# Layer 2's repeat of units as two nested loops, over units and over trips of four tiles

## The chip, the core and the metric

One core of one Trainium2 chip. The metric is the device time of the whole program in microseconds, lower is better; for the kernel before it is the median of three runs. The profile is one further execution of the same program, with its own time.

## What is computed

The reference is four graph attention layers with residuals on x (8192 x 128, float32) over one adjacency matrix (8192 x 8192, int32). Cut to what matters here:

```python
h = jnp.maximum(_layernorm(x), 0.0)           # before each layer; x = x + layer(h)
...
h = input @ W                                  # layer 2
e = leaky_relu((h @ a_src)[:, None] + (h @ a_dst)[None, :], 0.2)
valid = (adj > 0) & (h.sum(axis=1) != 0)[None, :]
att = where(valid, softmax(where(valid, e, -1e9), axis=1), 0.0)
L = valid.sum(axis=1)
attention = where(att >= 1e-4, att, 0.0) * L[:, None]
attention = where((att.max(axis=1) > 1e-4)[:, None], attention, 0.0)
return elu(h + attention @ h)
```

Layer 2 is the one that matters. It drops the attention weights below 1e-4. The other layers have no such threshold. The adjacency is drawn with an edge probability that falls with the numbers of both nodes, `clip(0.000976562 * w_i * w_j, 0, 1)` with `w` proportional to `(1 + i) ** -0.5` and scaled to mean 1, so the first rows have the most edges.

## The kernel before, in words

The 8192 nodes are 64 tiles of 128 (KT). A sweep takes one group of 4 tiles (512 rows of the attention) against all 64 tiles of columns; 16 groups make a layer, and four layers follow one another in layer 0 to 3. The adjacency is packed into bits in layer 0 and kept in SBUF. For each column tile DVE makes q (128 x 512) from a row, a column R and the unpacked mask in one instruction (L676), and TensorE multiplies q by the values of that tile, 128 x 129, in four blocks (L1047). The 129th column sums the denominator. What DVE, ACT and TensorE do for the outputs of one group (scaling, ELU, residual, statistics, transposes, projection for the next layer) is placed by hand at fixed tiles inside the next group's sweep (`finish`, `sweep`, `between`); SP issues the DMAs of rows in the same order.

Layer 2 first runs as if nothing were dropped. Then the kernel finds which tiles of rows (units) could hold a weight under the threshold. `smallest`, `logarithms` and `thresholds` (L790 to L820) work out for each row tau, the value that a column's s2 must reach for the weight to be kept, and compare it with the smallest s2 of all columns, `least`. A row with tau >= least gives its tile's number, 1 to 64; others give 0. The maximum over all rows, made by POOL (L485), is `found`; where some column is invalid it is 64. `units_known` writes `redo_units = max(found, 1)` as an integer (L824). DVE (L955), TensorE (L1122), ACT (L1371) and SP (L453) each load it into a register and loop over that many units, from unit 0 up. At least one unit is thus always computed again, with the weights under the threshold left out.

One unit, 128 rows against 64 column tiles, is worked out like this. DVE copies two columns (L828, L829), TensorE spreads them over the partitions (L1022), and ACT copies them into a row tile (L1341). The 64 tiles go in four chunks of 16. DVE unpacks a chunk for a whole group of rows with eight instructions (`planes`, L649), and two chunks have a buffer each. ACT takes the unit's 128 rows of it as bf16 (L1345). DVE compares with tau (`kept`, 16 instructions, L842) and then makes q (16 instructions, L850). TensorE counts the edges (L1105) and sums q times values (L1109). q has a ring of 16 tiles. The unpacking of the chunk after next is put between the comparisons and the q of a chunk. `outputs_of_unit` (DVE L854, ACT L1349) makes the 128 new rows and their projection for layer 3, and SP stores them over the first ones. Layer 3 starts when every engine has left the loop: DVE and TensorE wait at its end for the unit's projection.

Layer 3 starts with `start_of_layer` on DVE; its first `planes` are at L649 too.

Of the kernel before, what the change touches and what calls it, by code (L numbers as in the profile page):

```python
# [7 lines left out]
P = 128  # L8
F = 128
# [11 lines left out]
UNIT_RING = 16  # L21
# [17 lines left out]
UNIT_STEPS = KT + 12  # L39
# [13 lines left out]
RMAX = bass.bass_isa.ReduceOp.max  # L53

# [24 lines left out]
class Rows:  # L79


    def __init__(self, layer, value, unit=False):
# [4 lines left out]
        self.tiles = bass.ds(value, 1) if unit else slice(value * BLOCKS, (value + 1) * BLOCKS)  # L87
        self.to = REPROJECT if unit else layer + 1
        self.swept = None if unit else layer * GROUPS + value

        self.two = not unit and value == 0 and layer in ONE_SWEEP

        self.last = not unit and value == LAST and layer + 1 in ONE_SWEEP

    def tile(self, b):
        return self.tiles if self.unit else slice(self.value * BLOCKS + b, self.value * BLOCKS + b + 1)
# [48 lines left out]
def build(nc, x, adj, ws, avs, out):  # L145
# [10 lines left out]
    x3 = nc.dram_tensor("x_of_layer_3", (N, F), F32).ap()  # L156
# [5 lines left out]
    with ExitStack() as ctx:  # L162
# [11 lines left out]
        wh1 = sb("wh1", [P, KT, F + 1], F32)  # L174
# [14 lines left out]
        h_sum = sb("h_sum", [P, KT], F32)  # L189
# [5 lines left out]
        s = sb("s", [P, 2, KT], F32)  # L195
# [7 lines left out]
        m_late = sb("m_late", [P, BLOCKS], F32)  # L203
        factor = sb("factor", [P, BLOCKS], F32)
        early4 = sb("early4", [P, BLOCKS], F32)
# [11 lines left out]
        s1_of_2 = sb("s1_of_2", [P, KT], F32)  # L217
        s2_of_2 = sb("s2_of_2", [P, KT], F32)
        least = sb("least", [P, 2], F32)
        found = sb("found", [P, 2], F32)  # L220
        some_invalid = sb("some_invalid", [P, 1], F32)
        redo_units = sb("redo_units", [P, 1], I32)
        columns_2 = sb("columns_2", [P, 2], F32)
# [16 lines left out]
        def flat(t):  # L240
# [5 lines left out]
        wh = wh1[:, :, 0:F]  # L246
# [8 lines left out]
        wh_rows, number, valid = (after_layer_0[:, a:b] for a, b in ((0, F), (F, F + KT), (F + KT, F + 2 * KT)))  # L255
# [8 lines left out]
        mask_of_unit = flat(adj_int).bitcast(BF16).rearrange("p (t i) -> p t i", i=P)  # L264
        q_of_unit = flat(q)[:, 0:UNIT_RING * P].rearrange("p (n i) -> p n i", i=P)
        kept_of_unit = flat(q).bitcast(U8)[:, UNIT_RING * P * 4:UNIT_RING * P * 4 + N].rearrange(
            "p (t i) -> p t i", i=P)
# [5 lines left out]
        mean2_0, ve_0, rt_0, sd_0, rs_0, nm_0 = s2_of_2, den, t2, s1_of_2, recs, tau  # L273
# [67 lines left out]
        unit_row_ready = sem("unit_row_ready")  # L341
        unit_unpacked = sem("unit_unpacked")
# [23 lines left out]
        def _(sp):  # L366
# [20 lines left out]
            sources = [x, xs, xs, x3]  # L387
            targets = [xs, xs, x3, out]
# [56 lines left out]
            for k in range(LAYERS):  # L445
# [17 lines left out]
        def _(pool):  # L463
# [19 lines left out]
            for n, to in enumerate([scales(st)[0][:, :] for st in starts] + [found[:, 0:1], found[:, 1:2], S[:, :]]):  # L483
                pool.wait_ge(smax_ready, n + 1)
                nc.gpsimd.partition_all_reduce(to, smax[:, :], P, RMAX).then_inc(S_ready, 1)  # L485
                if n == LATE[1].n:
                    for t in range(KT):
                        nc.gpsimd.memset(number[:, t:t + 1], float(t + 1)).then_inc(numbered, 1)

        @block.vector  # L490
        def _(dve):
            steps = Steps(dve, dve_steps)
            redo = Steps(dve, unit_steps)

# [80 lines left out]
            def columns_of_2():  # L575
                steps.did(nc.vector.tensor_copy(s2_of_2[:, :], s[:, 1, :]))
                steps.did(nc.vector.tensor_copy(s1_of_2[:, :], s[:, 0, :]))
# [5 lines left out]
            def total_of_h(k):  # L583
                sums = h_sum[:, :] if k == 3 else h_sum[:, 0:GROUPS]
# [242 lines left out]
            def sweep_of_unit(u):  # L827
# [3 lines left out]
                def unpack_for_unit(c):  # L831
                    if c >= 2:
                        dve.wait_ge(unit_mask_ready, u.value * CHUNKS + (c - 1))
                    planes(bits[:, u.value // BLOCKS, c * JC:(c + 1) * JC, :], c % 2).then_inc(unit_unpacked, 1)

                unpack_for_unit(0)
                unpack_for_unit(1)
                dve.wait_ge(unit_row_ready, u.value + 1)
                for c in range(CHUNKS):
                    dve.wait_ge(unit_mask_ready, u.value * CHUNKS + (c + 1))  # L840
                    for t in range(c * JC, (c + 1) * JC):
                        redo.did(nc.vector.scalar_tensor_tensor(kept_of_unit[:, t, :], tau_of_unit, column(s2_of_2, t),  # L842
                                                                mask_of_unit[:, t, :], ALU.is_le, ALU.mult))
                    if c + 2 < CHUNKS:
                        unpack_for_unit(c + 2)
                    redo.settle()
                    for t in range(c * JC, (c + 1) * JC):
                        if t >= UNIT_RING:
                            dve.wait_ge(unit_q_used, u.value * KT + (t + 1 - UNIT_RING))
                        nc.vector.scalar_tensor_tensor(q_of_unit[:, t % UNIT_RING, :], r_of_unit, column(R, t),  # L850
                                                       kept_of_unit[:, t, :], ALU.max, ALU.mult)\
                            .then_inc(unit_q_ready, 1)

            def outputs_of_unit(u):  # L854
                dve.wait_ge(unit_q_used, u.value * KT + KT)
                counts = acc[0][:, 1, 0:1]
                nc.vector.scalar_tensor_tensor(rec4[:, 0:1], counts, 1.0 / MASK_VALUE, recs[:, u.tiles],
# [91 lines left out]
            for k in range(LAYERS):  # L949
# [3 lines left out]
                if k == 2:  # L953
                    units_known()
                    with dve.Fori(0, dve.value_load(redo_units[0:1, 0:1], min_val=1, max_val=KT)) as value:  # L955
                        u = Rows(2, value, unit=True)
                        redo.at(value * UNIT_STEPS)
                        sweep_of_unit(u)
# [5 lines left out]
        def _(pe):  # L964
# [136 lines left out]
            def sweep_of_unit(u):  # L1101
                for c in range(CHUNKS):
                    pe.wait_ge(unit_mask_ready, u.value * CHUNKS + (c + 1))
                    for t in range(c * JC, (c + 1) * JC):
                        nc.tensor.matmul(acc[0][:, 1, 0:1], mask_of_unit[:, t, :], validb[:, t:t + 1],  # L1105
                                         start=(t == 0), stop=(t == KT - 1))
                    for t in range(c * JC, (c + 1) * JC):
                        pe.wait_ge(unit_q_ready, u.value * KT + (t + 1))
                        nc.tensor.matmul(acc[0][:, 0, 0:F + 1], q_of_unit[:, t % UNIT_RING, :], vals[:, t, :],  # L1109
                                         start=(t == 0), stop=(t == KT - 1)).then_inc(unit_q_used, 1)  # L1110


            for k in range(LAYERS):
# [5 lines left out]
                if k == 2:  # L1119
                    pe.wait_ge(acc_free, 3 * GROUPS)  # L1120
                    pe.wait_ge(redo_known, 1)
                    with pe.Fori(0, pe.value_load(redo_units[0:1, 0:1], min_val=1, max_val=KT)) as value:  # L1122
# [3 lines left out]
                        sweep_of_unit(u)  # L1126
# [5 lines left out]
        def _(act):  # L1132
# [132 lines left out]
            def copy_wh(g):  # L1265
# [3 lines left out]
                if g.unit:  # L1269
                    nc.scalar.activation(wh[:, g.tiles, :], projected[:, 0, 0:1, 0:F], ACT.Copy)  # L1270
                    nc.scalar.activation(s[:, :, g.tiles].rearrange("p c b -> p b c"), projected[:, 0, 0:1, F:F + 2],
# [67 lines left out]
            def sweep_of_unit(u):  # L1339
                act.wait_ge(unit_row_done, u.value + 1)  # L1340
                nc.scalar.activation(rrow[:, 0, 0:2 * P], ps_bc[:, 0:2 * P], ACT.Copy).then_inc(unit_row_ready, 1)  # L1341
                for c in range(CHUNKS):
                    act.wait_ge(unit_unpacked, u.value * CHUNKS + (c + 1))
                    block_of_unit = (u.value + c * BLOCKS) % BLOCKS
                    nc.scalar.activation(mask_of_unit[:, c * JC:(c + 1) * JC, :],  # L1345
                                         mask[:, c % 2, :, bass.ds(block_of_unit * P, P)], ACT.Copy)\
                        .then_inc(unit_mask_ready, 1)
# [16 lines left out]
            for k in range(LAYERS):  # L1364
# [4 lines left out]
                if k == 2:  # L1369
                    act.wait_ge(redo_known, 1)  # L1370
                    with act.Fori(0, act.value_load(redo_units[0:1, 0:1], min_val=1, max_val=KT)) as value:  # L1371
                        u = Rows(2, value, unit=True)
                        sweep_of_unit(u)
# [24 lines left out]
```

## Time and profile before

| what | value |
|---|---|
| median of three runs (lowest, highest) | 4015.39 us (4013.88, 4015.58) |
| the profiled execution's own time | 4017.89 us |
| its span, first to last instruction | 4016.0 us |
| busy: PE, DVE, ACT, POOL | 3924.8, 3621.3, 1128.7, 10.2 us |
| mean granted TensorE clock | 0.991 |
| HBM read, written | 305.53 MB, 21.17 MB |

PE is TensorE, PEld its weight loads, which overlap it. A queue's name with q (PEldq, DVEq, ACTq, SPq) is an engine's sequencer, whose own instructions are not counted as busy. The clock of 1.00 in a stretch is full speed, 0.50 half of it.

### The profile page before, as it was taken

How to read it: one execution, taken by the hardware profiler on the slowest of the kernel's cores; microseconds unless marked ns; L12 is line 12 of the kernel's file. 1: busy time of each engine (PE TensorE's matmuls, PEld its weight loads, DVE VectorE, ACT ScalarE, POOL GpSimd, SP SyncE). 2: the span in 40 equal slices, each digit the busy share in tenths (PEclk: the TensorE clock that was granted, in tenths of full speed). 3: DMA queues.
4: the chain of work that ended last, by engine and by line, in shares of the span. 5: the costliest groups of instructions: out<-in, count | busy, mean ns of one | idle time of the engine just before them, and what ended most of it. 6: DMA issues, size and time to landing. Idle time of an engine off the chain costs nothing.

```text
span 4016.0 us, 88535 instructions
## 1 busy us (share of the span) xinstructions
PE 3924.8 (98%) x37901; PEld 3914.9 (97%) x37901; DVE 3621.3 (90%) x7914; ACT 1128.7 (28%) x2397; POOL 10.2 (0%) x98
## 2 busy tenths in 40 slices
PE   6999999999999999999999999999995999999999
PEld 6999999999999999999999999999995999999999
DVE  6888888888889999999998999999997999999998
ACT  6666666666641111111133111111112000000000
POOL 0000000000000000000000000000000000000000
PEclk9999999999999999999999999999997999999999
DMA  7787878787700000000001000000000000000000
GB/s 221 263 273 261 273 260 274 260 269 265 240 12 14 17 12 17 14 17 12 14 12 56 17 14 16 12 14 17 12 12 11 12 14 17 14 14 14 17 14 12
DMA packets 163146, 332.41 MB, mean 83 GB/s; under 512 B 12608, under 2 KB 87488, under 8 KB 162752
## 3 DMA queue, kind: packets, MB, share of 16 engines
q1 hardware_dynamic: 162752, 326.75, 24.8%
q8 instruction: 297, 4.87, 0.5%
q14 instruction: 97, 0.79, 0.1%
HBM read 305.53 MB, written 21.17 MB: 81 GB/s over the span
## 4 chain that ended last, share of the span: by engine, by line
PE 95%; DVE 2%; ACT 2%; issue 1%; POOL 0%; DVEq 0%; POOLq 0%; ACTq 0%
PE acc L1047 90%; PE ps_pack L983 2%; PE ps_wh L1065 1%; ACT vals L1219 1%; PE ps_wh L1059 1%; DVE q L676 0%; DVE q L842 0%; DVE q L850 0%; DVE vals L558 0%; DVE mask L649 0%; ACT adj_bf L1146 0%; DVE q L538 0%; PE acc L1109 0%; PE ps_bc L1022 0%; PE acc L1001 0%
## 5 line engine op out<-in xcount | busy, mean ns | idle before, releaser
L1047 PE MATMUL acc<-vals,q 128*128 128x129 f32 x32640 | 3731.2, 276 | 8.3 <-DVE q L676 8.3
L1047 PEld LDWEIGHTS acc<-vals,q 128*128 128x128 f32 x32640 | 3679.7, 192 | 9.9 <-issue 9.2
L676 DVE SCALAR_TENSOR_TENSOR q<-rrow,R,mask 128x512 f32<-128x512 f32 x3968 | 2840.6, 749 | 227.0 <-PE acc L1047 78.5
L1146 ACT ACTIVATE adj_bf<-adj_int,threshold 128x1024 bf16<-128x1024 int32 x512 | 584.2, 1143 | 119.5 <-PE ps_pack L983 79.0
L649 DVE TENSOR_SCALAR mask<-bits 128x512 uint16<-128x512 uint16 (+1 forms) x2080 | 444.5, 292 | 8.7 <-DMA rrow<-rows 4.6
L1230 ACT ACTIVATE xnew<-acc,rec 128x128 f32<-128x128 f32 x248 | 70.4, 365 | 899.3 <-DVE rec L707 802.9
L983 PEld LDWEIGHTS ps_pack<-packer,adj_bf 128*128 128x128 bf16 x4096 | 140.7, 96 | 8.1 <-ACT bits L1153 3.5
L983 PE MATMUL ps_pack<-packer,adj_bf 128*128 128x32 bf16 x4096 | 142.6, 176 | 4.3 <-ACT bits L1153 3.3
L1237 ACT ACTIVATE e<-xnew 128x512 f32<-128x512 f32 x48 | 30.3, 631 | 397.6 <-DVE xnew L737 314.2
L1250 ACT ACTIVATE e<-xnew,nm,rs 128x128 f32<-128x128 f32 x193 | 79.4, 481 | 216.9 <-DVE nm L530 216.9
L1245 ACT ACTIVATE sd<-ve 128x4 f32<-128x4 f32 (+1 forms) x49 | 9.9, 202 | 363.3 <-DVE ve L511 363.3
L1146 ACT ACTIVATION_READ_ACCUMULATOR adj_bf<-adj_int,threshold 128x1 f32 x512 | 97.6, 191 | 0.0
L737 DVE SCALAR_TENSOR_TENSOR xnew<-mean,none,xnew 128x128 f32<-128x128 f32 x192 | 66.3, 347 | 31.0 <-ACT xnew L1230 31.0
L1257 ACT ACTIVATE hT<-ps_wh 128x512 f32<-128x512 f32 x32 | 19.1, 597 | 244.7 <-PE ps_wh L1059 244.7
L1153 ACT ACTIVATE bits<-ps_pack 128x512 uint16<-128x512 f32 x64 | 38.2, 597 | 163.5 <-PE ps_pack L983 163.5
L676 DVE SCALAR_TENSOR_TENSOR q<-rrow,tau,mask 128x512 f32<-128x512 f32 x112 | 79.9, 748 | 3.3 <-PE acc L1047 1.6
L1274 ACT ACTIVATE wh<-ps_wh 128x512 f32<-128x512 f32 x48 | 28.7, 597 | 161.5 <-PE ps_wh L1065 161.5
L1261 ACT ACTIVATE hT<-ps_wh 128x128 f32<-128x128 f32 x65 | 17.1, 277 | 200.4 <-PE ps_wh L1059 200.4
L497 DVE BATCH_NORM_STATS2 stats<-xnew 128x6 f32<-128x128 f32 x193 | 56.2, 292 | 0.1
L1065 PE MATMUL ps_wh<-w_sb,hT 128*128 128x130 f32 x386 | 52.6, 280 | 1.8 <-ACT hT L1261 1.8
L518 DVE RECIPROCAL rs<-sd 128x4 f32<-128x4 f32 (+1 forms) x49 | 8.5, 174 | 50.3 <-ACT sd L1245 50.3
L1065 PEld LDWEIGHTS ps_wh<-w_sb,hT 128*128 128x128 f32 x386 | 48.1, 195 | 2.5 <-ACT hT L1261 2.5
(186 smaller groups left out, 853.6 us busy)
## 6 DMA issues: line engine op xcount, KB each, us to landing
adj_int<-in_adj_dram SPq DMA_DIRECT2D x512, 512.0 KB, 4.7
rrow<-rows SPq DMA_DIRECT2D x60, 256.0 KB, 3.2
x_between_layers<-xnew SPq DMA_DIRECT2D x32, 256.0 KB, 4.0
xin<-x_between_layers SPq DMA_DIRECT2D x32, 256.0 KB, 2.7
xin<-in_x_dram SPq DMA_DIRECT2D x16, 256.0 KB, 4.8
wh_of_layer<-wh SPq DMA_DIRECT2D x1, 4096.0 KB, 16.9
x_of_layer<-xnew SPq DMA_DIRECT2D x16, 256.0 KB, 2.3
xin<-x_of_layer SPq DMA_DIRECT2D x16, 256.0 KB, 2.7
```

Of the source, the lines that this page charges most:

```text
L497: st.did(nc.vector.bn_stats(stats[:, b, :], xnew[:, b, :]))
L649: last = nc.vector.tensor_scalar(mask_words[:, buf, :, b, :], words, amount, ONES, op, ALU.bitwise_and)
L676: nc.vector.scalar_tensor_tensor(q[:, j % RING, :], row, column(R_, t), mask[:, c % 2, j, :], ALU.max, ALU.mult).then_inc(q_ready, 1)
L737: last = nc.vector.scalar_tensor_tensor(o[:, b, :], mean[:, :], none4[:, b:b + 1], o[:, b, :], ALU.mult, ALU.add)
L983: last = nc.tensor.matmul(ps_pack[:, at:at + WORDS], adj_bf[:, i % BIN_RING, t * P:(t + 1) * P], packer[:, i % BLOCKS, :], start=(i == 0 a ...
L1047: last = nc.tensor.matmul(to, q[:, j % RING, b * P:(b + 1) * P], vals[:, t, :], start=first, stop=(t == KT - 1 or g.two and t == EARLY - 1 ...
L1059: last = nc.tensor.transpose(ps_tr[:, b * P:(b + 1) * P], h[:, b, :], ident[:, :])
L1065: last = nc.tensor.matmul(projected[:, b // 2, b % 2, :], hT[:, b, :], w_sb[:, g.layer + 1, :], start=True, stop=True)
L1146: nc.scalar.activation(adj_bf[:, n % BIN_RING, :], adj_int[:, n % ADJ_RING, :], ACT.Sign, bias=threshold[:, 0:1], accum_out=degree_parts[: ...
L1219: last = nc.scalar.activation(vals[:, t, :], wh1[:, t, :], ACT.Copy, scale=scales(st)[4][:, t:t + 1])
L1230: last = nc.scalar.activation(o[:, b, :], acc[g.parity][:, b // 2, at:at + F], ACT.Copy, scale=by[:, b:b + 1])
L1250: last = nc.scalar.activation(h[:, b, :], xnew[:, b, :], ACT.Relu, bias=nm[:, b:b + 1], scale=rs[:, b:b + 1])
```

## The change

The four-chunk sweep of a unit becomes an inner loop of trips, each over four tiles. A trip first copies what it needs of the dynamic tiles to fixed places: DVE s2, R and the validity (three instructions), ACT the values (128 x 516). DVE unpacks four tiles with eight instructions, ACT makes the mask, DVE compares four times and makes q four times, TensorE counts and sums, and DVE and ACT wait until TensorE has used the trip's q before the next trip. There is one buffer of everything. TensorE accumulates over a loop whose length is not known when it is built, so a product of zeros (`packer`, set to zero by POOL after layer 0) opens and another closes the sum.

Three counts are made now. `redo_counts[:, 0]` is max(found, 1), the units, as before. `redo_counts[:, 1]`, the trips of each unit, is min(max(found x 16, 1), 16). `redo_counts[:, 2]`, the shift to a spare 65th tile, is 64 where found is 0 and else 0. `found` at 0 gives one unit of one trip that writes to the spare tile of x3, wh1, s and h_sum. `found` at 1 or more gives all 16 trips for each unit, written where they were. The arrays grow by one tile for that, several small arrays move into space that is free after layer 0, and one ELU instruction on DVE is moved ahead of the wait for the exponential. The core of the diff:

```diff
-UNIT_RING = 16
+TRIP = 4
+TRIPS = KT // TRIP
...
-    x3 = nc.dram_tensor("x_of_layer_3", (N, F), F32).ap()
+    x3 = nc.dram_tensor("x_of_layer_3", (N + P, F), F32).ap()
-        wh1 = sb("wh1", [P, KT, F + 1], F32)
+        wh1 = sb("wh1", [P, KT + 1, F + 1], F32)
-        h_sum = sb("h_sum", [P, KT], F32)
+        h_sum = sb("h_sum", [P, KT + 1], F32)
-        s = sb("s", [P, 2, KT], F32)
+        s = sb("s", [P, 2, KT + 1], F32)
...
-                    units = sp.value_load(redo_units[0:1, 0:1], min_val=1, max_val=KT)
+                    units = sp.value_load(redo_counts[0:1, 0:1], min_val=1, max_val=KT)
+                    spare = sp.value_load(redo_counts[0:1, 2:3], min_val=0, max_val=KT)
...
-                        sp.dma_start(by_tile(x3)[u], xnew[:, 0, :]).then_inc(redo_stored, 16)
+                        sp.dma_start(by_tile(x3)[(u + spare) % (KT + 1)], xnew[:, 0, :]).then_inc(redo_stored, 16)
...
+                    pool.wait_ge(adj_packed, GROUPS * PIECES)
+                    nc.gpsimd.memset(packer[:, :, :], 0.0).then_inc(nothing_ready, 1)
...
-                nc.vector.tensor_scalar(redo_units[:, :], found[:, 1:2], 1.0, None, ALU.max).then_inc(redo_known, 1)
+                steps.did(nc.vector.tensor_scalar(redo_counts[:, 0:1], found[:, 1:2], 1.0, None, ALU.max))
+                steps.did(nc.vector.tensor_scalar(redo_counts[:, 2:3], found[:, 1:2], 0.0, float(KT), ALU.is_equal,
+                                                  ALU.mult))
+                steps(nc.vector.tensor_scalar(found[:, 1:2], found[:, 1:2], float(TRIPS), 1.0, ALU.mult, ALU.max))
+                nc.vector.tensor_scalar(redo_counts[:, 1:2], found[:, 1:2], float(TRIPS), None, ALU.min)\
+                    .then_inc(redo_known, 1)
...
+            def trip_of_unit(u, i):
+                p = u.value * TRIPS + i
+                tiles = bass.ds(i * TRIP, TRIP)
+                nc.vector.tensor_copy(s2_of_trip[:, :], s2_of_2[:, tiles])
+                nc.vector.tensor_copy(R_of_trip[:, :], R[:, tiles])
+                nc.vector.tensor_copy(validb_of_trip, validb[:, tiles])
+                for b in range(PLANES):
+                    op, amount = (ALU.logical_shift_left, 6 - b) if b <= 6 else (ALU.logical_shift_right, 1)
+                    last = nc.vector.tensor_scalar(mask_words[:, 0, 0:TRIP, b, :], bits[:, u.value // BLOCKS, tiles, :],
+                                                   amount, ONES, op, ALU.bitwise_and)
+                last.then_inc(unit_unpacked, 1)
                 dve.wait_ge(unit_row_ready, u.value + 1)
...
+                dve.wait_ge(unit_mask_ready, p + 1)
+                for t in range(TRIP):
+                    trip.did(nc.vector.scalar_tensor_tensor(kept_of_unit[:, t, :], tau_of_unit, column(s2_of_trip, t),
+                                                            mask_of_unit[:, t, :], ALU.is_le, ALU.mult))
+                trip.settle()
+                for t in range(TRIP):
+                    nc.vector.scalar_tensor_tensor(q_of_unit[:, t, :], r_of_unit, column(R_of_trip, t),
+                                                   kept_of_unit[:, t, :], ALU.max, ALU.mult).then_inc(unit_q_ready, 1)
+                dve.wait_ge(unit_q_used, p + 1)
...
+                dve.wait_ge(unit_elu_neg, u.value + 1)
+                redo(nc.vector.scalar_tensor_tensor(o[:, 0, :], o[:, 0, :], 0.0, xin[:, 0, :], ALU.max, ALU.add))
                 dve.wait_ge(unit_elu_exp, u.value + 1)
-                redo(nc.vector.scalar_tensor_tensor(o[:, 0, :], o[:, 0, :], 0.0, xin[:, 0, :], ALU.max, ALU.add))
...
+                    units = dve.value_load(redo_counts[0:1, 0:1], min_val=1, max_val=KT)
+                    trips = dve.value_load(redo_counts[0:1, 1:2], min_val=1, max_val=TRIPS)
+                    with dve.Fori(0, units) as value:
...
+                        rows_of_unit(u)
+                        with dve.Fori(0, trips) as i:
+                            trip.at((value * TRIPS + i) * TRIP)
+                            trip_of_unit(u, i)
...
+            def trip_of_unit(u, i):
+                p = u.value * TRIPS + i
+                pe.wait_ge(unit_mask_ready, p + 1)
+                for t in range(TRIP):
+                    nc.tensor.matmul(counts_of_unit, mask_of_unit[:, t, :], validb_of_trip[:, t:t + 1],
+                                     start=False, stop=False, skip_group_check=True)
+                for t in range(TRIP):
+                    pe.wait_ge(unit_q_ready, p * TRIP + (t + 1))
+                    last = nc.tensor.matmul(acc[0][:, 0, 0:F + 1], q_of_unit[:, t, :], vals_of_trip[:, t, :],
+                                            start=False, stop=False, skip_group_check=True)
+                last.then_inc(unit_q_used, 1)
...
+                    pe.wait_ge(nothing_ready, 1)
+                    units = pe.value_load(redo_counts[0:1, 0:1], min_val=1, max_val=KT)
+                    trips = pe.value_load(redo_counts[0:1, 1:2], min_val=1, max_val=TRIPS)
+                    with pe.Fori(0, units) as value:
                         u = Rows(2, value, unit=True)
+                        nc.tensor.matmul(acc[0][:, 0, 0:P], nothing, nothing, start=True, stop=False,
+                                         skip_group_check=True)
...
+                        with pe.Fori(0, trips) as i:
+                            trip_of_unit(u, i)
+                        nc.tensor.matmul(acc[0][:, 0, 0:P], nothing, nothing, start=False, stop=True,
+                                         skip_group_check=True).then_inc(unit_swept, 1)
...
+            def trip_of_unit(u, i):
+                p = u.value * TRIPS + i
+                nc.scalar.activation(vals_of_trip[:, :, :], vals[:, bass.ds(i * TRIP, TRIP), :], ACT.Copy)
+                act.wait_ge(unit_unpacked, p + 1)
+                block_of_unit = u.value % BLOCKS
+                nc.scalar.activation(mask_of_unit[:, :, :], mask[:, 0, 0:TRIP, bass.ds(block_of_unit * P, P)], ACT.Copy)\
+                    .then_inc(unit_mask_ready, 1)
+                act.wait_ge(unit_q_used, p + 1)
...
+                    units = act.value_load(redo_counts[0:1, 0:1], min_val=1, max_val=KT)
+                    trips = act.value_load(redo_counts[0:1, 1:2], min_val=1, max_val=TRIPS)
+                    spare = act.value_load(redo_counts[0:1, 2:3], min_val=0, max_val=KT)
+                    with act.Fori(0, units) as value:
+                        u = Rows(2, value, unit=True, into=(value + spare) % (KT + 1))
+                        rows_of_unit(u)
+                        with act.Fori(0, trips) as i:
+                            trip_of_unit(u, i)
                         outputs_of_unit(u)
```

## Rows read from the trace of the kernel before

**Rows 1.** The page's second part: busy tenths of each engine in 40 slices.

```profile
PE   6999999999999999999999999999995999999999
DVE  6888888888889999999998999999997999999998
```

**Rows 2.** Busy time by stretch: stretch, its length, then each engine's busy time (instructions), PEclk.

```profile
3034.90:3074.00 39.10, 22.57 (x192) 22.00 (x192) 37.11 (x145) 5.60 (x3) 0.00 (x0) 0.79 0.01 1
3074.00:3090.00 16.00, 3.87 (x14) 3.01 (x14) 7.51 (x35) 7.57 (x16) 0.35 (x1) 0.65 0.07 20
3090.00:3096.00 6.00, 6.00 (x29) 6.00 (x30) 6.00 (x10) 0.00 (x0) 0.00 (x0) 0.52 0.01 1
3096.00:3160.00 64.00, 64.00 (x576) 64.00 (x575) 63.86 (x128) 1.41 (x5) 0.00 (x0) 1.00 0.03 10
```

**Rows 3.** The tile adj_int in the repeat: line, operation, count, duration in ns, starts.

```profile
L842 DVE SCALAR_TENSOR_TENSOR q<-rrow,s_of,adj_int x64: 343/347/357, 3034.9 to 3067.5; 128x128 uint8<-128x128 f32 x64
```

**Rows 4.** Timeline, from layer 2's last tail to the start of layer 3: start, length, engine, line.

```profile
3022.13 0.17 DVE L503 TENSOR_TENSOR mean<-stats 128x4 f32<-128x4 f32 x1
3022.21 0.16 DVE L504 TENSOR_TENSOR ve<-stats 128x4 f32<-128x4 f32 x1
...
3026.76 0.15 DVE L828 COPY columns<-r 128x1 f32 x1 [1.14 <-issue]
3026.89 0.15 DVE L829 COPY columns<-tau 128x1 f32 x1
...
3031.53 1.06 PE L1022 MATMUL ps_bc<-ident,columns 128*128 128x128 f32 x4
3031.77 0.60 ACT L1274 ACTIVATE wh<-ps_wh 128x512 f32<-128x512 f32 x1 [2.19 <-PE ps_wh L1065]
3032.27 0.18 ACT L1276 ACTIVATE s<-ps_wh 128x8 f32<-128x8 f32 x1
3032.70 0.38 ACT L1341 ACTIVATE rrow<-ps_bc 128x256 f32<-128x256 f32 x1 [0.25 <-PE ps_bc L1022]
3032.97 3.70 ACT L1345 ACTIVATE adj_int<-mask 128x2048 bf16 x2
3034.91 4.29 DVE L842 SCALAR_TENSOR_TENSOR q<-rrow,s_of,adj_int 128x128 uint8<-128x128 f32 x16 [4.48 <-ACT adj_int L1345]
...
3039.12 1.70 DVE L649 TENSOR_SCALAR mask<-bits 128x512 uint16 x8
3040.73 4.29 DVE L850 SCALAR_TENSOR_TENSOR q<-rrow,R,q 128x128 f32<-128x128 f32 x16
3041.13 5.27 PEld L1109 LDWEIGHTS acc<-vals,q 128*128 128x128 f32 x32 [5.70 <-DVE q L850]
3041.13 5.46 PE L1109 MATMUL acc<-vals,q 128*128 128x129 f32 x32 [5.62 <-DVE q L850]
3041.26 1.91 ACT L1345 ACTIVATE adj_int<-mask 128x2048 bf16 x1 [4.58 <-DVE mask L649]
...
3049.13 1.71 DVE L649 TENSOR_SCALAR mask<-bits 128x512 uint16 x8
...
3051.00 1.91 ACT L1345 ACTIVATE adj_int<-mask 128x2048 bf16 x1 [7.83 <-DVE mask L649]
...
3059.76 4.43 PE L1109 MATMUL acc<-vals,q 128*128 128x129 f32 x32 [2.75 <-DVE q L850]
...
3068.38 5.48 PE L1109 MATMUL acc<-vals,q 128*128 128x129 f32 x32 [3.81 <-DVE q L850]
3073.99 0.16 DVE L857 SCALAR_TENSOR_TENSOR rec<-acc,recs 128x1 f32<-128x1 f32 x1 [1.74 <-PE acc L1109]
...
3083.04 0.17 ACT L1271 ACTIVATE s<-ps_wh 128x2 f32 x1
...
3083.43 1.71 DVE L649 TENSOR_SCALAR mask<-bits 128x512 uint16<-128x512 uint16 x8 [3.09 <-ACT s L1271]
```

**Rows 5.** The tile redo_units: the sequencers' loads of the count, duration in ns, start.

```profile
L1371 ACTq TENSOR_LOAD <-redo_units x1: 468/468/468, 3031.8 to 3031.8; - x1
```

**Rows 6.** DMA: the instruction queue (packets, MB), and an issue with its time to landing.

```profile
q8 instruction: 297, 4.87, 0.5%
...
adj_bf<-wh_of_layer SPq DMA_DIRECT2D x1, 64.0 KB, 1.9
```

More of the change, by code:

```diff
@@ L38 @@
 REPROJECT = 4
-UNIT_STEPS = KT + 12
+UNIT_STEPS = 12
 TINY = 2.0 ** -120
@@ L79, with __init__ @@
 class Rows:
-    def __init__(self, layer, value, unit=False):
+    def __init__(self, layer, value, unit=False, into=None):
         self.layer, self.value, self.unit = layer, value, unit
@@ L87, in __init__ @@
         self.tiles = bass.ds(value, 1) if unit else slice(value * BLOCKS, (value + 1) * BLOCKS)
+        self.into = bass.ds(into, 1) if unit and into is not None else self.tiles
         self.to = REPROJECT if unit else layer + 1
@@ L95, in tile @@
     def tile(self, b):
-        return self.tiles if self.unit else slice(self.value * BLOCKS + b, self.value * BLOCKS + b + 1)
+        return self.into if self.unit else slice(self.value * BLOCKS + b, self.value * BLOCKS + b + 1)
 class Steps:
@@ L254, in build @@
         after_layer_0 = flat(adj_bf).bitcast(F32)
-        wh_rows, number, valid = (after_layer_0[:, a:b] for a, b in ((0, F), (F, F + KT), (F + KT, F + 2 * KT)))
+        wh_rows, number, valid, s1_of_2, s2_of_2 = (
+            after_layer_0[:, a:b] for a, b in ((0, 128), (128, 192), (192, 256), (256, 320), (320, 384)))
+        s2_of_trip, R_of_trip, m_late, factor, early4, columns_2, least = (
+            after_layer_0[:, a:a + n] for a, n in ((384, 4), (388, 4), (392, 4), (396, 4), (400, 4), (404, 2), (406, 2)))
         rrow_late = after_layer_0[:, W:2 * W]
@@ L385, in _ @@
                 load_piece(0, i)
-            sources = [x, xs, xs, x3]
-            targets = [xs, xs, x3, out]
+            sources = [x, xs, xs, x3[0:N, :]]
+            targets = [xs, xs, x3[0:N, :], out]
             def load_rows(k, v):
@@ L493, in _ @@
             redo = Steps(dve, unit_steps)
+            trip = Steps(dve, trip_steps)
             def statistics(st, g, b):
@@ L825, in units_known, with rows_of_unit @@
+                nc.vector.tensor_scalar(redo_counts[:, 1:2], found[:, 1:2], float(TRIPS), None, ALU.min)\
+                    .then_inc(redo_known, 1)
                 dve.wait_ge(redo_known, 1)
-            def sweep_of_unit(u):
+            def rows_of_unit(u):
                 nc.vector.tensor_copy(columns_2[:, 0:1], r[:, u.tiles])
                 nc.vector.tensor_copy(columns_2[:, 1:2], tau[:, u.tiles]).then_inc(unit_columns, 1)
[L831 to L837, printed above, removed]
-                dve.wait_ge(unit_row_ready, u.value + 1)
[L839 to L852, printed above, removed]
@@ L854, in outputs_of_unit @@
             def outputs_of_unit(u):
-                dve.wait_ge(unit_q_used, u.value * KT + KT)
-                counts = acc[0][:, 1, 0:1]
-                nc.vector.scalar_tensor_tensor(rec4[:, 0:1], counts, 1.0 / MASK_VALUE, recs[:, u.tiles],
+                dve.wait_ge(unit_swept, u.value + 1)
+                nc.vector.scalar_tensor_tensor(rec4[:, 0:1], counts_of_unit, 1.0 / MASK_VALUE, recs[:, u.tiles],
                                                ALU.mult, ALU.mult).then_inc(unit_scale_ready, 1)
@@ L1269, in copy_wh @@
                 if g.unit:
-                    nc.scalar.activation(wh[:, g.tiles, :], projected[:, 0, 0:1, 0:F], ACT.Copy)
-                    nc.scalar.activation(s[:, :, g.tiles].rearrange("p c b -> p b c"), projected[:, 0, 0:1, F:F + 2],
+                    nc.scalar.activation(wh_and_spare[:, g.into, :], projected[:, 0, 0:1, 0:F], ACT.Copy)
+                    nc.scalar.activation(s[:, :, g.into].rearrange("p c b -> p b c"), projected[:, 0, 0:1, F:F + 2],
                                          ACT.Copy).then_inc(wh_ready[g.to], 1)
@@ L1337, in last_tail, with rows_of_unit @@
                     copy_wh(g)
-            def sweep_of_unit(u):
+            def rows_of_unit(u):
                 act.wait_ge(unit_row_done, u.value + 1)
                 nc.scalar.activation(rrow[:, 0, 0:2 * P], ps_bc[:, 0:2 * P], ACT.Copy).then_inc(unit_row_ready, 1)
[L1342 to L1347, printed above, removed]
+            def trip_of_unit(u, i):
[6 more added lines that the diff above has]
+                act.wait_ge(unit_q_used, p + 1)
             def outputs_of_unit(u):
```

51 lines of the change are left out of this document (17 added, 34 removed).

## The prediction

> **What bounds the kernel now.** I read the busy slices first. PE and DVE are at nine tenths nearly everywhere, and the one deep hollow after the start is the 31st slice, about 3012 to 3112 us [rows 1]. The change leaves every sweep outside that hollow alone: no instruction of L676 or L1047 is touched. So only the way from the end of layer 2 to the start of layer 3 can move the time, and it is a chain with nothing beside it: layer 3 cannot start before the repeat is over. The stretches inside it come second: between 3034.9 and 3074 DVE is busy 37.11 of 39.10 us [rows 2]. That is the old sweep of the repeated unit, and DVE bounds it, because two mask buffers and a ring of 16 keep ACT and TensorE beside it. Third, the comparisons' line: L842 ran 64 times [rows 3], so exactly one unit was repeated, at full length. That is what `found` = 0 and `found` = 1 give alike, and the trace cannot tell them apart. Last, the timeline of the hollow [rows 4]: the unit's columns are copied at 3026.76, its row tile is made at 3032.70, the comparisons begin at 3034.91, and the last sum is ready at 3073.99, where `outputs_of_unit` takes over.
>
> **Which count.** The new kernel tells them apart, and everything hangs on it: 0 gives one trip, 1 gives 16. I worked `found` out from the reference's own arithmetic on its inputs with seed 0, in double precision. In layer 2 the smallest s2 is -4.223. Row 2 of tile 0 has 212 edges and s1 = 4.154, its log denominator is 9.474, so its tau is 9.474 + ln(1e-4) - 4.154 = -3.890, which is 0.333 above the smallest s2. It is the only row with tau >= least; the next best is 2.686 below. Random relative errors of 0.001 and 0.01 put on every projection and output moved the 0.333 to 0.335 and 0.314, so the arithmetic's rounding does not decide it. None of row 2's own edges falls under its tau; the kernel's test is coarser than that, and it repeats the tile all the same. So `found` is 1, units 1, trips 16, shift 0: the full repeat, and nothing goes to the spare tile.
>
> **One trip, step by step.** Everything in a trip is in series, since it has one buffer of each thing and ends with a wait for TensorE.
> - Turn of the loop and register work, DVE: the trace has no branch taken. Low end 0.2 us: the unit loop's end, from the end of ACT's L1271 (3083.04 + 0.17) to DVE's next L649 at 3083.43 [rows 4]. High end 1.1: the idle 1.14 before L828, with a load in it. I take 0.5, nearer the low end because no load is in a turn.
> - Three copies of four columns: small instructions follow at 0.08 (L503 to L504) to 0.13 us (L828 to L829) [rows 4]. With dynamic addresses I take 0.13: 0.4, low end 0.2.
> - Eight unpackings of 128 words instead of 512: eight of 512 took 1.70 [rows 4], and eight small ones at 0.08 would take 0.6. I take 1.0.
> - Hand to ACT: L649 ended at 3040.82 and ACT's L1345 started at 3041.26, 0.43; the next time 3050.84 to 3051.00, 0.16. I take 0.3.
> - The mask of 128 x 512: ACT's copy of that size took 0.60 (L1274); low end 0.38 (L1341). ACT's copy of the values, 0.6 too, lies beside DVE's copies and unpackings (1.4) and costs nothing while these last longer.
> - Back to DVE 0.03 (3032.97 + 1.90 to 3034.91), then four comparisons: 16 took 4.29 with one of 0.347 [rows 3, 4], so one follows the other at 3.94 / 15 = 0.263, and four take 1.14. The wait for them 0.04.
> - q and TensorE: first q to first product 0.40 (3040.73 to 3041.13), four products of 5.46 / 16 = 0.34, or 4.43 / 16 = 0.28 as at 3059.76; then 0.13 to DVE (3068.38 + 5.48 to 3073.99). The counting is over by then. I take 0.40 + 1.37 + 0.13 = 1.90, low end 1.64.
>
> The sum is 0.5 + 0.4 + 1.0 + 0.3 + 0.6 + 0.03 + 1.14 + 0.04 + 1.90 = 5.9 us a trip. The low ends make 4.4, the high ends 7.4. The old sweep paid for the same 4 of 64 tiles about 39.1 / 16 = 2.4 us [rows 2]. TensorE's products cost 0.34 rather than 0.28 where it had stood idle for long (that stretch of L1109 against the third); with 1.6 us of work in 5.9 I count on the slow ones.
>
> A rule speaks for a shorter turn. The Trainium skill, page Advanced Engine Details and Errata, section Control Flow Timing, gives a compare-and-branch about 108 ns. No row here shows a taken one. By it alone, a trip estimated with that page's 0.11 for the turn would be 5.5 and the time about 6 us lower than the forecast below.
>
> **The way in.** ACT loads three counts instead of one. Its load starts at 3031.8 (0.47 by itself [rows 5]) and L1341 follows at 3032.70, so a load with what follows it costs 0.9, and two more are 1.8. The row tile is made at 3034.50. ACT's copy of the values comes next (+0.28, as 3032.70 to 3032.97), and the mask 0.50 after it (as 3031.77 to 3032.27), done at 3035.88; comparisons begin at 3035.91, against 3034.91 before. DVE's second load (0.9) and three small instructions (0.3), TensorE's second load and SP's second load lie beside group 15's transposes and projection, which hold TensorE until 3031.5; if that cover were gone they would cost at most 1.2. POOL's write of zeros comes in layer 1 and waits for packing that is over with layer 0; POOL idles there. SP issues the same transfers.
>
> **The way out.** Trip 0 ends 1.14 + 0.04 + 1.90 later, at 3038.99. Fifteen more make 88.6, and 0.3 goes to the closing product and the last branch: the sum is ready at 3127.9, against 3073.99: +53.9. The moved ELU instruction takes its 0.3 under the exponential: -0.3. The rest of the unit is as it was. Layer 3 began with TensorE at a clock of 0.52 for its first 6 us anyway and at 1.00 after [rows 2], so a longer slow stretch before it costs nothing more. The larger arrays and the moved small ones change no shape: nothing. The change is 15 p - 35.0 with p the trip: +53.6 at 5.9, +31 at 4.4, +76 at 7.4.
>
> The profiled execution would be 4017.9 + 53.6 = 4071.5. It stands 2.5 above the median of the runs, so the median becomes 4015.4 + 53.6 = **4069 us**, +1.3%.
>
> **Rivals.**
> - *One trip (faster).* If `found` is 0 on the chip, the sweep is over after one trip and the sum is ready at 3039.3: 34.7 less, and 0.3 less: 3980.4 us. For it: most draws of such inputs (I worked out three other seeds) have no row near the threshold, and the trace does not exclude it. Against: the 0.333 above. It decides where no row's tau reaches the smallest s2. Chance 0.11.
> - *The loop's turn fetches instructions.* A jump back may find its target gone, and the engine must fetch it. Instructions come in packets of 4.87 MB / 297 = 16.4 KB [rows 6], and no row times such a stall; the nearest is a transfer of 64 KB that landed after 1.9 us. One such fetch in each of 15 turns adds 28 us: 4097 us; one on DVE and one after it on ACT or TensorE, 4126. Against: a trip has some 30 instructions an engine. Chance 0.15. The Trainium skill, page Runtime: NRT & Kernel Launch, section Instruction fetch mechanics, has this rule: a branch taken to outside the two pages at hand stalls for a fetch; no run here shows it yet.
> - *The trip overlaps more than I say,* so that it comes near the old sweep's 2.4 us: 15 x 2.4 - 35 = +1, no change. For it there is only DVE's own work, 1.14 x 2 + 1.4 = 3.7, and that is already longer. Chance 0.02.
>
> **How the numbers follow.** The forecast has 0.72, with a range of its own of 4046 to 4091. With the fetch rival the range goes to 4112, which holds one fetch a turn on top of a somewhat longer trip. It leaves out the one-trip case and the worst of the fetches. A measurement of this kernel can tell 0.2%, 8 us, from no change. Faster has 0.11, the same 0.02, slower the forecast and the fetches, 0.87.
>
> **What would show it.** In the profile after: L649-like unpackings of 128 words eight for a trip, 128 in all, and 64 comparisons, if 16 trips ran; 8 and 4 if one did. One trip's period of 5.9 us, and comparisons starting near 3035.9. Idle DVE of some 2.5 us a trip, waiting for ACT (0.9) and TensorE (1.5). A gap over 1 us after each trip's last product would be the fetch. The prediction is wrong if four comparisons are all there is, or if the sweeps outside 3026 to 3140 have changed.

## The result and the profile after

The kernel after took 4074.97 us (median of four runs, 4074.35 to 4075.13), the kernel before 4015.32 us in the runs beside it: a ratio of 1.0149, 95% interval 1.0131 to 1.0167. The change costs 59.65 us; 53.6 were forecast.

The profiled execution of after took 4074.35 us with a span of 4072.6. The busy slices of after, answering to [rows 1]:

```profile
PE   6999999999999999999999999999974999999999
DVE  7888888888899999999989999999965999999998
```

The hollow is now two slices wide. Outside it no digit of PE has changed, and four of DVE's differ by one. The stretch of the trips, answering to the first of [rows 2] (stretch, length, busy time of PE, PEld, DVE, ACT, POOL, then PEclk):

```profile
3033.00:3130.00 97.00, 35.77 (x182) 30.09 (x183) 55.41 (x292) 18.91 (x30) 0.00 (x0) 0.50 0.00 0
```

DVE was busy 95% of the old sweep and is busy 57% of this one. TensorE's granted clock is 0.50 (1.2 GHz) over the whole stretch, where it was 0.79 on average before. The comparisons' line, answering to [rows 3] (count, duration in ns, first and last start):

```profile
L862 DVE SCALAR_TENSOR_TENSOR q<-rrow,adj_bf,adj_int x64: 343/345/352, 3032.6 to 3128.8; 128x128 uint8<-128x128 f32 x64
```

Sixty-four comparisons over 96 us: all 16 trips were run, so `found` was 1. The timeline of one trip and of the way out, answering to [rows 4]:

```profile
3039.01 1.14 DVE L862 SCALAR_TENSOR_TENSOR q<-rrow,adj_bf,adj_int 128x128 uint8<-128x128 f32 x4 [0.82 <-ACT adj_int L1378]
...
3040.18 1.14 DVE L866 SCALAR_TENSOR_TENSOR q<-rrow,adj_bf,q 128x128 f32<-128x128 f32 x4
...
3040.59 2.09 PE L1130 MATMUL acc<-adj_bf,q 128*128 128x129 f32 x8 [1.30 <-DVE q L866]
3043.12 0.17 DVE L851 COPY adj_bf<-adj_bf 128x4 f32 x1 [1.80 <-PE acc L1130]
3043.23 0.63 ACT L1375 ACTIVATE adj_bf<-vals 128x516 f32 x1 [4.25 <-PE acc L1130]
...
3043.65 0.91 DVE L856 TENSOR_SCALAR mask<-bits 128x128 uint16 x8
3044.71 0.63 ACT L1378 ACTIVATE adj_int<-mask 128x512 bf16 x1 [0.85 <-DVE mask L856]
3045.37 1.14 DVE L862 SCALAR_TENSOR_TENSOR q<-rrow,adj_bf,adj_int 128x128 uint8<-128x128 f32 x4 [0.82 <-ACT adj_int L1378]
...
3129.58 2.09 PE L1130 MATMUL acc<-adj_bf,q 128*128 128x129 f32 x8 [1.29 <-DVE q L866]
...
3132.05 0.16 DVE L872 SCALAR_TENSOR_TENSOR rec<-acc,recs 128x1 f32<-128x1 f32 x1 [1.74 <-PE acc L1155]
```

One trip goes from 3039.01 to 3045.37: 6.36 us from its first comparison to that of the next trip, which is called its period below. The work is nearly a series, each engine's row beginning where another's ends. Two overlaps are left: TensorE's products begin (3040.59) while DVE still makes q (3040.18 to 3041.32), and ACT's copy of the values (0.63) lies beside DVE's copies and unpacking. From the first comparison at 3032.61 to that of the last trip at 3128.00 are 15 periods of 6.36.

**Where the time went.** TensorE's first transposes of layer 2's last group started at 3027.29 before and at 3024.45 after. The DVE instruction at the head of the way to them (its output is nm) starts 1.90 us earlier in both, and the new counts come behind it. I take the difference of 2.84 us to be the two executions' own: the profile of before stood 2.5 us above its median and that of after 0.6 below, and over the ten profiles of this case these transposes start anywhere from 3022.82 to 3027.85. So I measure from there. The sum is ready (start of L857 before, of L872 after) 46.70 us later before and 107.60 after: +60.90. From the sum to the start of layer 3 it is 9.44 before and 9.16 after (3141.21 - 3132.05), the 0.3 of the moved ELU instruction. From there to the end of the span it is 1.2 us shorter (931.4 for 932.6). That is hardly the change's doing: four of the ten profiles, before, unrolled and the trips of 8 and of 16, have 932.4 to 932.6 there, and the other six 931.3 to 931.6. Why there are two groups stays open. 60.9 - 0.3 - 1.2 = 59.4, against 59.65 between the medians.

### The profile page after: what moved, and what is told of

The parts are those of the page before. It is cut to its first block, busy times and chain, and to the rows that moved or that the text cites. A ratio compares the mean times of both kernels' runs of the same rounds, so it can differ in the third digit from the quotient of the medians.

```text
span 4072.6 us, 88935 instructions
## 1 busy us (share of the span) xinstructions
PE 3935.5 (97%) x37903; PEld 3919.8 (96%) x37903; DVE 3635.6 (89%) x8061; ACT 1141.5 (28%) x2425; POOL 10.5 (0%) x99
## 4 chain that ended last, share of the span: by engine, by line
PE 94%; DVE 3%; ACT 2%; issue 1%; POOL 0%; DVEq 0%; ACTq 0%; POOLq 0%
PE acc L1068 88%; PE ps_pack L1004 2%; PE ps_wh L1086 1%; ACT vals L1249 1%; PE acc L1130 1%; DVE q L687 1%; PE ps_wh L1080 1%; DVE q L862 0%; DVE mask L856 0%; ACT adj_bf L1176 0%; ACT adj_int L1378 0%; DVE mask L660 0%; DVE q L866 0%; DVE vals L569 0%; PE ps_bc L1043 0%
## 5 line engine op out<-in xcount | busy, mean ns | idle before, releaser
L660 DVE TENSOR_SCALAR mask<-bits 128x512 uint16<-128x512 uint16 x2048 | 436.0, 285 | 7.9 <-DMA rrow<-rows 4.3
L1130 PE MATMUL acc<-adj_bf,q 128*128 128x129 f32 x128 | 33.4, 442 | 20.6 <-DVE q L866 20.6
```

The source lines that it names most:

```text
L660: last = nc.vector.tensor_scalar(mask_words[:, buf, :, b, :], words, amount, ONES, op, ALU.bitwise_and)
L1130: last = nc.tensor.matmul(acc[0][:, 0, 0:F + 1], q_of_unit[:, t, :], vals_of_trip[:, t, :], start=False, stop=False, skip_group_check=True)
```

## The experiments

Eight kernels were run, the first four beside the kernel before at 4015.18 us, the other four beside it at 4015.34. Each is the kernel after with the edit shown.

**One trip.** `found` is put to zero, so this kernel leaves out the repeat of tile 0 that the inputs ask for.

```diff
+                steps(nc.vector.tensor_scalar(found[:, 1:2], found[:, 1:2], 0.0, None, ALU.mult))
                 steps.did(nc.vector.tensor_scalar(redo_counts[:, 0:1], found[:, 1:2], 1.0, None, ALU.max))
```

> The changed kernel with `found` forced to 0 in `units_known`: one trip on tile 0, written to the spare tile; the repeat of tile 0 that `found` = 1 asks for is left out. Theory (the lost time is 15 serial trips of 6.36 us and nothing else): 4075.0 - 15 x 6.36 = 3979.6 us, four comparisons in the trace. Rival (something other than the trips, a DMA or the clock at the start of layer 3, holds layer 3 back as well): some us more, 3985 or above.

Measured: 3981.11 us, ratio 0.9915 (0.9898 to 0.9931). The comparisons' line, and the end of the only trip:

```profile
L863 DVE SCALAR_TENSOR_TENSOR q<-rrow,adj_bf,adj_int x4: 346/346/351, 3035.0 to 3035.8; 128x128 uint8<-128x128 f32 x4
```
```profile
3036.54 2.09 PE L1131 MATMUL acc<-adj_bf,q 128*128 128x129 f32 x8 [1.29 <-DVE q L867]
...
3039.03 0.16 DVE L873 SCALAR_TENSOR_TENSOR rec<-acc,recs 128x1 f32<-128x1 f32 x1 [1.75 <-PE acc L1156]
```

Four comparisons, and the sum is ready at 3039.03. The first transposes were at 3026.79 here, so that is 12.24 us for the 107.60 of the kernel after: 95.36 us less, 15 periods of 6.36. From the sum to layer 3 it is 9.16 us in both. So nothing but the trips holds layer 3 back. The median lies 1.5 us above the 3979.6 expected and below the rival's 3985; the 1.5 lies outside the repeat. Both sides of the change are now measured: with `found` = 0 it saves 34 us, with `found` = 1 it costs 60.

**Unrolled.** DVE and TensorE have the 16 trips written out, ACT keeps its loop.

```diff
-                tiles = bass.ds(i * TRIP, TRIP)
+                tiles = slice(i * TRIP, (i + 1) * TRIP)
...
-                        with dve.Fori(0, trips) as i:
+                        for i in range(TRIPS):
...
-                        with pe.Fori(0, trips) as i:
+                        for i in range(TRIPS):
```

> The changed kernel with the trips of DVE and TensorE written out 16 times (ACT keeps its loop), same buffers, waits and order. Theory (a trip is long because its steps are in series): only the turn's 0.3 us and some 0.3 us of register work go, 15 x 0.3 to 0.6, so 4066 to 4070 us, period 5.8 to 6.1 us. Rival (the loop's control, its branch, registers or instruction fetch, is what a trip costs over the old 2.4 us per four tiles): near 4015 us.

Measured: 4065.35 us, ratio 1.0125 (1.0108 to 1.0142). One trip of DVE:

```profile
3040.25 1.14 DVE L862 SCALAR_TENSOR_TENSOR q<-rrow,adj_bf,adj_int 128x128 uint8<-128x128 f32 x4 [0.82 <-ACT adj_int L1378]
...
3041.83 2.09 PE L1130 MATMUL acc<-adj_bf,q 128*128 128x129 f32 x8 [1.29 <-DVE q L866]
3043.95 0.17 DVE L851 COPY adj_bf<-adj_bf 128x4 f32<-128x4 f32 x1 [1.39 <-PE acc L1130]
3044.03 0.16 DVE L852 COPY adj_bf<-R 128x4 f32<-128x4 f32 x1
...
3044.17 0.90 DVE L856 TENSOR_SCALAR mask<-bits 128x128 uint16 x8
3045.89 1.14 DVE L862 SCALAR_TENSOR_TENSOR q<-rrow,adj_bf,adj_int 128x128 uint8<-128x128 f32 x4 [0.82 <-ACT adj_int L1378]
```

The period is 5.64 us, 0.72 less. From TensorE's last product (its end at 3043.92) to the first copy there is 0.03 us where the loop had 0.44 (3042.68 to 3043.12), and the three copies and the way to the unpacking take 0.22 (3043.95 to 3044.17) instead of 0.53. The edit takes out the loop and its dynamic addresses together, so only their place in the trace tells them apart: 0.4 us at the turn, in which DVE's sequencer also works out the first copy's address (85 ns), and 0.3 in the addresses that follow. 15 x 0.72 = 10.8 us, which is what the trace has up to the sum; between the medians it is 9.6. ACT keeps its loop, and its turn is just off the path: the mask starts 0.15 us behind the end of DVE's unpacking (3045.07 to 3045.22), as it did with the loop, and 0.75 us behind the start of ACT's copy of the values, where 0.54 was enough in the kernel after's first trip. Some 50 of the 60 us remain: the control of the loop is not what makes the change slow.

**Trips of 8 and of 16 tiles.** The size alone is changed. Buffers that would not fit lie in other free space.

```diff
-TRIP = 4
+TRIP = 8
...
-        vals_of_trip = after_layer_0[:, 1024:1024 + TRIP * (F + 1)].rearrange("p (t f) -> p t f", t=TRIP)
+        vals_of_trip = flat(adj_int).bitcast(F32)[:, 1024:1024 + TRIP * (F + 1)].rearrange("p (t f) -> p t f", t=TRIP)
```

> The changed kernel with trips of 8 tiles, 8 of them; the values' copy lies in another free array. By the steps read from the trace after, a trip of T tiles lasts 2.91 + 0.865 T us. Theory: period 9.8 us, 8 x 9.83 = 78.6 against 16 x 6.36 = 101.8, so 4075 - 23 = 4052 us. Rival (cost goes by tiles alone): 4075 us. Rival (cost goes by trips alone): 4024 us.

> The changed kernel with trips of 16 tiles, 4 of them. Theory: period 2.91 + 0.865 x 16 = 16.8 us, 67.0 in all, 4075 - 35 = 4040 us while TensorE stays at half clock; if 16 products in a row bring the clock up, each costs 0.26 instead of 0.43 and it is 4031. Rival (cost goes by tiles alone): 4075 us.

Measured: 4052.26 us, ratio 1.0093 (1.0076 to 1.011), and 4036.44 us, ratio 1.0055 (1.0038 to 1.0071). The comparisons of the first run from 3033.8 to 3103.8, less 7 x 0.263 within the last trip: seven periods of 9.74 us on average for 9.83 expected. Six are 9.80 to 9.83 and one is 9.42, the one in which eight products took 3.43 us and not 3.81. The steps' sum, 2.91 us for each trip and 0.865 for each tile, holds at 8. With 16 the time lies between the two values given. TensorE's products of its four trips, and the clock of the stretch that holds the second:

```profile
3040.26 6.42 PE L1131 MATMUL acc<-adj_int,q 128*128 128x129 f32 x32 [4.12 <-DVE q L867]
3056.39 5.23 PE L1131 MATMUL acc<-adj_int,q 128*128 128x129 f32 x32 [4.12 <-DVE q L867]
3071.23 6.30 PE L1131 MATMUL acc<-adj_int,q 128*128 128x129 f32 x32 [4.12 <-DVE q L867]
3087.14 5.21 PE L1131 MATMUL acc<-adj_int,q 128*128 128x129 f32 x32 [4.12 <-DVE q L867]
```
```profile
3052.00:3068.00 16.00, 6.08 (x58) 5.72 (x55) 11.84 (x49) 3.83 (x2) 0.00 (x0) 0.71 0.00 0
```

Sixteen products took 5.23 us in the second trip, with a mean clock of 0.71 in the stretch: one followed the other at 0.43 us at first and at 0.22 later. They took 6.42 in the first trip. The three periods, 16.13, 14.84 and 15.91 us, go with these rows, and all lie under the 16.8 of half clock throughout. Four in a row, in the kernel after, stay at 0.50 and follow one another at 0.43.

**TensorE kept busy.** Products of constants go into a PSUM tile that nobody reads: in each trip 3 after the counting and 6 after q's products, or 6 and 12.

```diff
+                for _ in range(3):
+                    nc.tensor.matmul(ps_pack[:, 0:P], ident[:, :], ones[:, :], start=True, stop=True)
                 for t in range(TRIP):
                     pe.wait_ge(unit_q_ready, p * TRIP + (t + 1))
...
                 last.then_inc(unit_q_used, 1)
+                for _ in range(6):
+                    nc.tensor.matmul(ps_pack[:, 0:P], ident[:, :], ones[:, :], start=True, stop=True)
```

> The changed kernel with 9 products more in each trip on TensorE, of constants, into a PSUM tile that nothing reads: 3 after the counting and 6 after the products of q, sized to fit TensorE's idle stretches of 1.6 and 3.0 us at half clock (0.43 us each). Theory (the mis-sized term is TensorE's products at half clock, 2.09 us for four where the whole stretch showed a granted clock of 0.50): if the fuller engine brings the clock up, q's first to last product takes 1.6 instead of 2.5 us, period 5.5, 4075 - 14 = 4061 us. Rival (the products' time has nothing to do with the clock, or the clock stays down): 4075 us.

> As warm_9 with 18 products (6 and 12). At half clock they do not fit: 2.1 + 1.0 us a trip more, up to 4122 us. With the clock up they fit (12 x 0.226 = 2.7 us) and the time is that of warm_9's theory, 4061 us.

Measured: 4069.16 us, ratio 1.0133 (1.0116 to 1.015), and 4066.53 us, ratio 1.0128 (1.0111 to 1.0145). Stretches of the one with 9 (two rows) and of the one with 18, then q's products in two trips with 9, and two steps of a trip with 18:

```profile
3033.00:3045.00 12.00, 8.36 (x50) 7.59 (x50) 5.87 (x27) 2.80 (x6) 0.00 (x0) 0.64 0.00 1
3045.00:3070.00 25.00, 17.70 (x135) 15.99 (x133) 15.63 (x87) 5.68 (x9) 0.00 (x0) 0.93 0.00 0
```
```profile
3045.00:3070.00 25.00, 24.83 (x218) 23.64 (x217) 16.63 (x84) 5.53 (x9) 0.00 (x0) 1.00 0.00 0
```
```profile
3072.45 2.09 PE L1132 MATMUL acc<-adj_bf,q 128*128 128x129 f32 x8 [0.53 <-DVE q L866]
...
3078.82 1.28 PE L1132 MATMUL acc<-adj_bf,q 128*128 128x129 f32 x8 [0.53 <-DVE q L866]
```
```profile
3085.92 1.28 PE L1132 MATMUL acc<-adj_bf,q 128*128 128x129 f32 x8
...
3087.64 0.17 DVE L851 COPY adj_bf<-adj_bf 128x4 f32 x1 [0.99 <-PE acc L1132]
```

Where the clock is up, q's four products take 1.28 us for 2.09 and the period is 5.55 us for 6.36. With 9 products both happen in one kernel: ten trips have 1.28, six have 1.56 to 2.09, and the periods are 5.55 to 6.40. So the products were slow for their clock. The mean period is 5.63 us with 18 (3033.1 to 3118.4, less 0.79, over 15), which saves 10.9 us. At the end the closing product stands behind the last trip's 12 (start 3120.33, length 2.84), and the last trip's way from first comparison to sum is 5.73 us for 4.05 although its own products are 0.8 faster: 1.7 goes back. That makes 9.2, as the trace has up to the sum, and 8.4 between the medians. With 9 it is a mean period of 5.75 and again 1.7 at the end: 7.5 us in the trace, 5.8 between the medians; those 1.7 us stay unexplained. The 14 us I expected left out the trips in which the clock was not up and that queue at the end. The kernel is still 51 us above the one before: the clock is one cost of several.

**Ahead.** DVE's wait for TensorE moves behind the next trip's unpacking; ACT makes the mask first and then copies the values. TensorE now waits for the two late copies, and the opening product of the sum counts as one use of q, so that the first trip waits for that alone.

```diff
-                nc.vector.tensor_copy(R_of_trip[:, :], R[:, tiles])
-                nc.vector.tensor_copy(validb_of_trip, validb[:, tiles])
...
                 last.then_inc(unit_unpacked, 1)
+                dve.wait_ge(unit_q_used, p + u.value + 1)
+                nc.vector.tensor_copy(R_of_trip[:, :], R[:, tiles])
+                nc.vector.tensor_copy(validb_of_trip, validb[:, tiles]).then_inc(validb_copied, 1)
...
-                dve.wait_ge(unit_q_used, p + 1)
...
+                pe.wait_ge(validb_copied, p + 1)
                 pe.wait_ge(unit_mask_ready, p + 1)
...
+                pe.wait_ge(vals_copied, p + 1)
...
-                                         skip_group_check=True)
+                                         skip_group_check=True).then_inc(unit_q_used, 1)
...
-                nc.scalar.activation(vals_of_trip[:, :, :], vals[:, bass.ds(i * TRIP, TRIP), :], ACT.Copy)
+                act.wait_ge(unit_q_used, p + u.value + 1)
                 act.wait_ge(unit_unpacked, p + 1)
...
-                act.wait_ge(unit_q_used, p + 1)
+                nc.scalar.activation(vals_of_trip[:, :, :], vals[:, bass.ds(i * TRIP, TRIP), :], ACT.Copy)\
+                    .then_inc(vals_copied, 1)
```

> The changed kernel with DVE's wait for TensorE moved from the end of a trip to behind the next trip's unpacking, and ACT's copy of the values put behind its mask, so that the turn, one copy, the unpacking (some 1.7 us) and the values' copy lie beside TensorE's products. Theory (series of waits): period 4.9 to 5.0 us, 4075 - 21 = 4054 us. Rival (DVE's own work or the loop's control sets the trip): period stays near 6.4, 4075 us.

> The same edit on trips of 16 tiles. Theory: a trip falls from 14.8 to 12.1 us, three times, 4036.4 - 8 = 4028 us; still above the kernel before, whose sweep keeps DVE busy throughout. Rival: 4036 us.

Measured: 4048.83 us, ratio 1.0085 (1.0068 to 1.0102), and with trips of 16 4028.78 us, ratio 1.0034 (1.0021 to 1.0046). A trip of the first:

```profile
3082.77 2.09 PE L1134 MATMUL acc<-adj_bf,q 128*128 128x129 f32 x8 [1.23 <-DVE q L869]
3083.42 0.16 DVE L853 COPY adj_bf<-adj_bf 128x4 f32 x1
3083.49 0.90 DVE L856 TENSOR_SCALAR mask<-bits 128x128 uint16 x8
3085.00 0.17 DVE L860 COPY adj_bf<-R 128x4 f32 x1 [0.61 <-PE acc L1134]
3085.11 0.63 ACT L1382 ACTIVATE adj_int<-mask 128x512 bf16 x1 [3.43 <-PE acc L1134]
```

The unpacking ends at 3084.39, before the products at 3084.86, so it has left the path altogether. The period is 4.58 us, and 15 x 1.78 = 26.7 for 26.1 measured (21 expected, since I had the unpacking end behind the products). This one change of order on DVE and ACT is worth more than the whole control of the loop. With 16 tiles the same edit gives 7.7 us, 8 expected; the periods went from 16.13, 14.84 and 15.91 us to 12.44, 13.03 and 13.33, where the expectation had taken the shortest for all. It is the best of the nested loops with all 64 tiles, and still 13 us above the kernel before.

## Why the prediction was right

- *Which count*: right, and it decided the sign. The trace of before could not show it; the reference's arithmetic did, and the 64 comparisons over 96 us confirmed it. The rival of one trip was worked out as 3980.4 us and measured 3981.11 when its condition was made.
- *One trip, step by step*: in series, as said; 6.36 us for 5.9. By its terms: turn with the hand to DVE 0.44 (0.5 + 0.13), copies 0.53 (0.4), unpacking 0.91 (1.0), hand to ACT 0.15 (0.3), mask 0.63 (0.60), back to DVE 0.03, comparisons and their wait 1.17 (1.18), first q to last product 2.50 (0.40 + 1.37). The first five with the 0.03 and the 1.17 come to 3.86 for 4.14.
- *The mis-sized term is TensorE's products*: 0.41 + 2.09 us for 1.77. "Four products of 5.46 / 16 = 0.34" took the mean of a row in which the clock rose: in the trace of before, the granted clock is 0.50 from 3041.13 to 3044.00 and 1.00 from 3045.00 on, and the products follow one another at 0.43 us at first and at 0.22 at the end. It also left out that the last product's own length comes on top. At half clock throughout one follows the other at 0.43, and the last adds the rest. The two kernels with TensorE kept busy show that it is the clock. This 0.73 a trip, less the 0.28 that the other terms were too dear, makes 0.45 x 15 = 6.8 us, and the last trip's products 0.7 more. That the forecast came within 6 us is in part luck: the products alone would have put it 11.7 us too low, and terms that were too dear gave 4.7 of that back. The high end of 7.4 us a trip is given without its terms.
- *The way in*: +0.5 us for +1.0 (3024.45 to 3032.61 is 8.16, and 3027.29 to 3034.91 was 7.62). The comparisons begin at 3032.61, or 3035.45 with the 2.84 added, for 3035.9. The count's second and third load are shorter than the first, and [rows 5] had only a first one. Rows of the tile redo_counts of after:

```profile
L1404 ACTq TENSOR_LOAD <-redo_counts x1: 480/480/480, 3028.9 to 3028.9; - x1
L1405 ACTq TENSOR_LOAD <-redo_counts x1: 278/278/278, 3029.7 to 3029.7; - x1
L1406 ACTq TENSOR_LOAD <-redo_counts x1: 272/272/272, 3030.3 to 3030.3; - x1
```

- *The way out*: -0.3 us for the ELU instruction, as said. The sum: 53.6 + 6.8 + 0.7 - 0.5 = 60.6, as the trace has up to layer 3 (60.9 - 0.3); the 1.2 us of layer 3 above make it 59.4. The longer slow stretch cost layer 3 nothing, as said.
- *The fetch rival* did not happen. The instruction queue's row of the page, answering to [rows 6], and the inner loop's own rows on DVE's sequencer, with the branches of ACT and TensorE:

```profile
q8 instruction: 295, 4.83, 0.5%
```
```profile
L977 DVEq FUSED_REGOPS  x16: 85/85/85, 3025.1 to 3125.6; - x16
L977 DVEq ALU_OP  x16: 40/40/40, 3036.3 to 3131.7; - x16
L977 DVEq COMPARE_BRANCH  x16: 50/56/73, 3036.4 to 3131.8; - x16
L1410 ACTq COMPARE_BRANCH  x16: 40/45/45, 3036.4 to 3131.8; - x16
L1153 PEldq COMPARE_BRANCH  x16: 83/215/243, 3035.1 to 3130.5; - x16
```

Two packets fewer than before, where a fetch in every turn would have added 15 or more, and all 15 periods lie between 6.35 and 6.40 us: no turn stalled. The branch instruction took 56 ns on DVE in the middle, 45 on ACT and 215 on TensorE, and DVE's whole turn 0.4 us. The Trainium skill, page Advanced Engine Details and Errata, section Control Flow Timing, gives a compare-and-branch about 108 ns. The rows here lie on both sides of that, from half to twice, and on DVE the branch is the smaller part of a turn; the trip of 5.5 us that the prediction worked out from the page's figure did not come. The Trainium skill, page Runtime: NRT & Kernel Launch, section Instruction fetch mechanics, says that a branch taken to outside the two pages at hand stalls for a fetch. No run here shows such a branch, so its rule is neither borne out nor contradicted.
- *The overlap rival* was rightly given little as the kernel stood; with DVE's wait moved it goes to 4.58 us, far from 2.4.

What stays open: whether a finer test of the rows, one that looks at a row's own edges, would give `found` = 0 here (the reference's arithmetic says that no edge of row 2 falls under its tau) and cost less than the 34 us that one trip saves. It was not tried. Nor were the loop and its dynamic addresses taken out one at a time, or the edit of ahead joined with the one that keeps TensorE busy.

## What to carry to other kernels

When a change makes a cost depend on the data, work the data out before the durations: here one row of 8192 decides between -34 and +60 us. A pipelined stretch cut into small trips with one buffer of everything costs the sum of its engines' steps (6.36 us here for four tiles) where it cost only the longest (2.4); find what each wait at a trip's end holds up, and move it behind the work that does not need it, before blaming the loop. Price TensorE in such a trip at the clock it will have there, from rows that lie wholly at that clock.

## What was not expected of the hardware

- TensorE stood at a granted clock of 0.50 for all 97 us of trips in which it was busy 35.8 us, and the same work with 18 products of constants in each trip ran at 1.00 (2.4 GHz) from 3045 us on; four products took 2.09 and 1.28 us. With 9 such products the clock did not stay up, and a trip with 2.09 could follow one with 1.28.
- A second load of a count on the same engine took 0.28 us where the first took 0.48 (ACT; 0.32 and 0.55 on DVE).
- One turn of a loop with registers costs DVE 0.4 us, though the branch itself is 0.06, and three small copies with dynamic addresses, with the way to the next instruction, take 0.53 us instead of 0.22.
